# Depthwise convolution of a Mamba layer: two taps summed on VectorE, two as diagonal matmuls on TensorE

## The diff under test

VectorE computes the sum of the two oldest taps' products in fp32 and writes it as bf16 to a new buffer `old`; TensorE does the two newest taps with eight diagonal matmuls a pair and adds `old` with two identity matmuls. GpSimd builds eight diagonal blocks a pair in place of sixteen. In VectorE's program `old_taps(n+7)` stands between the two `ub` products of pair n, and the chunk's last one behind the last scan; ahead of the loop they stand among the weight casts.

```diff
@@ TensorE, conv(n)
-                    for j in range(4):
-                        col = ((half * 2 + hl) * 4 + j) * P
-                        i = e.matmul(psb[2 + half], diag[n % 2][:, col:col + P],
-                                     xcr[n % 2][:, half * 520 + 1 + j:half * 520 + 1 + j + TCM],
-                                     start=(hl == 0 and j == 0), stop=(hl == 1 and j == 3))
+                    for j in range(2):
+                        col = ((half * 2 + hl) * 2 + j) * P
+                        e.matmul(psb[2 + half], diag[n % 2][:, col:col + P],
+                                 xcr[n % 2][:, half * 520 + 3 + j:half * 520 + 3 + j + TCM],
+                                 start=(hl == 0 and j == 0), stop=False)
+            e.wait_ge(m_old, n + 1)
+            for half in range(2):
+                i = e.matmul(psb[2 + half], ident[:], old[n % 2][:, half * TCM:(half + 1) * TCM],
+                             start=False, stop=True)
             i.then_inc(m_cv, 1)
@@ ScalarE, xc_out(n), and GpSimd, taps(n), for n >= 2
+                e.wait_ge(m_old, n - 1)
@@ VectorE
+        def old_taps(n):
+            p = n % 8
+            e.wait_ge(m_xcev, n + 1)
+            e.wait_ge(m_diag, n + 1)
+            if n >= 2:
+                e.wait_ge(m_cv, n - 1)
+            for half in range(2):
+                ci = 2 * p + half
+                e.drain()
+                e.tensor_scalar(tmp[:], xcr[n % 2][:, half * 520 + 1:half * 520 + 1 + TCM],
+                                convw[:, 4 * ci:4 * ci + 1], None, op0=ALU.mult)
+                e.drain()
+                i = e.scalar_tensor_tensor(old[n % 2][:, half * TCM:(half + 1) * TCM],
+                                           xcr[n % 2][:, half * 520 + 2:half * 520 + 2 + TCM],
+                                           convw[:, 4 * ci + 1:4 * ci + 2], tmp[:],
+                                           op0=ALU.mult, op1=ALU.add)
+            i.then_inc(m_old, 1)
@@ VectorE, ahead of the loop
-        for g in range(1, 5):
+        w_cast(1)
+        for g in range(2, 5):
             w_cast(g)
+            old_taps(g - 2)
         m_stats(1)
         w_cast(5)
+        old_taps(3)
         m_rstd(1)
         m_norm(1, 0)
         m_norm(1, 1)
         w_cast(6)
+        old_taps(4)
         w_cast(7)
+        old_taps(5)
+        old_taps(6)
...
         m_evac(1, 3)
+        old_taps(7)
@@ VectorE, the loop
                 ub_out(n, 0)
+                if k + 1 < NKM and p >= 1:
+                    old_taps(n + 7)
                 ub_out(n, 1)
                 clip(n)
...
                 scan(n)
+            if k + 1 < NKM:
+                old_taps(8 * k + 15)
@@ GpSimd, taps(n)
-            one = bass.AP(ident[:].tensor, ident[:].offset, [row, [0, 16], [1, P]])
-            w = whl[:, 16 * p:16 * (p + 1)]
-            each = bass.AP(w.tensor, w.offset, [list(w.ap[0]), [1, 16], [0, P]])
-            e.tensor_mul(blocks(diag[n % 2][:], 0, P, 16, P), one, each).then_inc(m_diag, 1)
+            one = bass.AP(ident[:].tensor, ident[:].offset, [row, [0, 8], [1, P]])
+            w = whl[:, 8 * p:8 * (p + 1)]
+            each = bass.AP(w.tensor, w.offset, [list(w.ap[0]), [1, 8], [0, P]])
+            e.tensor_mul(blocks(diag[n % 2][:], 0, P, 8, P), one, each).then_inc(m_diag, 1)
```

More of the change, by code:

```diff
@@ L84, in build_nc @@
     halo = sb("halo", BASE + 1216, 64, BF16)
-    whl = sb("whl", BASE + 1344, 128, BF16)
+    whl = sb("whl", BASE + 1344, 64, BF16)
     bns = sb("bns", BASE + 1632, 24, F32)
@@ L112, in build_nc @@
     ub = [sb(f"ub{i}", F0 + 155648 + i * 4096, 1024, F32) for i in range(2)]
-    diag = [sb(f"diag{i}", F0 + 163840 + i * 4096, 2048, BF16) for i in range(2)]
+    diag = [sb(f"diag{i}", F0 + 163840 + i * 2048, 1024, BF16) for i in range(2)]
+    old = [sb(f"old{i}", F0 + 167936 + i * 2048, 1024, BF16) for i in range(2)]
     xcr = [sb(f"xcr{i}", F0 + 172032 + i * 2080, 1040, BF16) for i in range(2)]
@@ L122, in build_nc @@
     xt = [sb(f"xt{i}", F0 + 191040 + i * 4096, 1024, F32) for i in range(4)]
+    tmp = sb("tmp", F0 + 207424, 512, F32)
     win_stage = [sb(f"win_stage{i}", F0 + o, 2048, F32)
@@ L180, in build_nc @@
                                             S("m_xnt"))
+    m_old = S("m_old")
     m_xpe, m_ub, m_clip, m_scan, m_y, m_res = (S("m_xpe"), S("m_ub"), S("m_clip"), S("m_scan"),
@@ L1151, in dve_program @@
         for hl in range(2):
-            dst = blocks(whl[:], 4 * hl, 8, NCI, 4)
+            dst = blocks(whl[:], 2 * hl, 4, NCI, 2)
             if hl == 0:
-                e.tensor_copy(dst, blocks(convw[:], 0, 4, NCI, 4))
+                e.tensor_copy(dst, blocks(convw[:], 2, 4, NCI, 2))
                 e.drain()
             else:
-                e.tensor_sub(dst, blocks(convw[:], 0, 4, NCI, 4), blocks(whl[:], 0, 8, NCI, 4)
+                e.tensor_sub(dst, blocks(convw[:], 2, 4, NCI, 2), blocks(whl[:], 0, 4, NCI, 2)
                              ).then_inc(m_init, 1)
```

## The program it belongs to

```python
xz = x @ W_in                                  # 2048 x 1024 per core, W_in 1024 x 4096
xc, z = jnp.split(xz, 2, axis=-1)
xt = conv_general_dilated(xc^T, conv_w, window_strides=(1,), padding=[(3, 0)],
                          feature_group_count=D_INNER)   # conv_w: 2048 channels x 4 taps
u = silu(xt^T)
xp = u @ W_x
dt_raw, B_raw = jnp.split(xp, 2, axis=-1)
dt = clip(softplus(dt_raw @ W_dt + b_dt), 0.0001, 1.0)
ub = u * (B_raw @ W_Bp)
h[t] = h[t-1] * (1 - dt[t]) + ub[t]
y = (h + D_param * u) * silu(z)
return y @ W_out
```

## Baseline

| what | value |
|---|---|
| time, median of 3 runs | 2004.5 us (1979.66 to 2036.32) |
| profiled execution: its own time / span | 1990.7 us / 1989.2 us |
| busy in the span: TensorE, VectorE, ScalarE, GpSimd | 91%, 35%, 24%, 12% |
| all convolution matmuls (L434), 512 of them | 125.8 us busy |
| GpSimd's diagonal builds (L1240), 32 of them | 115.1 us busy, 3596 ns each |
| 150 to 250 us: busy TensorE, VectorE; granted clock | 97.40 us, 37.72 us; 0.81 |
| 350 to 450 us: busy TensorE, VectorE; granted clock | 93.07 us, 47.17 us; 0.98 |
| 600 to 650 us: busy TensorE, VectorE; granted clock | 27.58 us, 14.34 us; 0.81 |

### One profiled run, no edit

The page is one execution under the profiler, slowest core; times in us unless marked ns, Lnnn a source line. Parts: engine busy times, 40 slices in busy tenths (PEclk is TensorE's granted clock), DMA queues, the critical chain, the costliest instruction groups (busy, mean ns, idle before and its releaser), DMA issues.

```text
span 1989.2 us, 22921 instructions; the slowest of 8 cores (1961.4 to 1989.2 us)
## 1 busy us (share of the span) xinstructions
PE 1818.1 (91%) x8600; PEld 819.9 (41%) x8600; DVE 690.9 (35%) x1057; ACT 474.3 (24%) x591; POOL 244.7 (12%) x235
## 2 busy tenths in 40 slices
PE   4999999999865699999999969988978999999999
PEld 2433434433322344444444434444534444444444
DVE  5264256365362331322312136344313123131111
ACT  1355156165260120211201101132212012021010
POOL 2645136154020000000000100000000000000000
PEclk9988889999978799999999979998989999999999
DMA  8875345444405701111110272333191020210101
GB/s 263 147 113 85 85 85 85 97 90 64 146 24 184 248 23 64 43 34 73 43 64 22 37 167 93 106 128 127 63 329 53 32 75 22 80 45 25 64 1 53
DMA packets 48523, 178.11 MB, mean 90 GB/s; under 512 B 6399, under 2 KB 6655, under 8 KB 46112
## 3 DMA queue, kind: packets, MB, share of 16 engines
q1 hardware_dynamic: 34560, 115.50, 17.8%
q0 software_dynamic: 5792, 31.79, 11.2%
q10 hardware_dynamic: 8064, 29.36, 3.9%
HBM read 174.87 MB, written 52.43 MB: 114 GB/s over the span
## 4 chain that ended last, share of the span: by engine, by line
PE 78%; DVE 7%; DMA 6%; issue 3%; ACT 3%; DVEq 2%; SPq 1%; POOL 0%; ACTq 0%; POOLq 0%
PE ps_s L562 32%; PE ps_s L585 15%; PE ps_s L395 8%; PE ps_s L483 6%; PE ps_s L434 5%; PE ps_s L695 3%; PE ps_s L624 3%; PE ps_s L612 3%; PE ps_s L653 3%; DMA wd<-wd_c 2%; DMA ar<-xs 2%; DVE bns L867 1%; DVE th L922 1%; DMA xr<-xs 1%; DVE ub L934 1%
## 5 line engine op out<-in xcount | busy, mean ns | idle before, releaser
L562 PE MATMUL ps_s<-fxnt,wgu 128*128 128x512 bf16 x3072 | 672.0, 381 | 18.6 <-DVE hsb L1038 15.3
L562 PEld LDWEIGHTS ps_s<-fxnt,wgu 128*128 128x128 bf16 x3072 | 301.0, 98 | 383.1 <-issue 27.7
L585 PE MATMUL ps_s<-wd,hsb 128*128 128x512 bf16 x1536 | 335.7, 381 | 0.0
L1038 DVE TENSOR_TENSOR hsb<-gs,ps_s 128x512 bf16<-128x512 f32 x192 | 131.8, 687 | 478.1 <-ACT gs L809 477.4
L809 ACT ACTIVATE gs<-ps_s 128x512 f32<-128x512 f32 x192 | 114.8, 598 | 751.1 <-PE ps_s L562 750.1
L395 PE MATMUL ps_s<-xnt,win 128*128 128x512 bf16 x1024 | 263.1, 416 | 2.4 <-ACT xcr L720 1.2
L585 PEld LDWEIGHTS ps_s<-wd,hsb 128*128 128x128 bf16 x1536 | 150.8, 98 | 183.0 <-issue 3.8
L395 PEld LDWEIGHTS ps_s<-xnt,win 128*128 128x128 bf16 x1024 | 102.4, 105 | 147.0 <-issue 78.5
L434 PE MATMUL ps_s<-xcr,diag 128*128 128x512 bf16 x512 | 125.8, 402 | 9.2 <-ACT u L729 9.2
L1022 DVE SCALAR_TENSOR_TENSOR xr<-ps_s,xr 128x512 f32<-128x512 f32 x64 | 41.2, 685 | 253.0 <-PE ps_s L585 253.0
L483 PE MATMUL ps_s<-wout,yb 128*128 128x512 bf16 x512 | 119.5, 397 | 4.8 <-POOL yb L1252 4.8
(11 more groups left out here) (97 smaller groups left out, 1163.7 us busy)
## 6 DMA issues: line engine op xcount, KB each, us to landing
xr<-xs SPq DMA_DIRECT2D x60, 512.0 KB, 3.9
wgu<-wgu_c SPq DMA_DIRECT2D x48, 512.0 KB, 11.3
xt<-x SPq DMA_DIRECT2D x24, 512.0 KB, 9.1
wgu_c<-wgu_i POOLq DMA_DIRECT2D x24, 512.0 KB, 7.0
wd<-wd_c SPq DMA_DIRECT2D x48, 256.0 KB, 6.7
ar<-xs SPq DMA_DIRECT2D x20, 512.0 KB, 5.0
win_stage<-w_in SPq DMA_DIRECT2D x8, 1024.0 KB, 13.7
xs<-xt SPq DMA_DIRECT2D x16, 512.0 KB, 2.6
```

Of the source, the lines that this page charges most:

```text
L562: i = e.matmul(psb[2 * (hi % 2) + gu], wgu[hi][:, col:col + P], fxnt[c % 2][:, dj * 512:(dj + 1) * 512], start=(dj == 0), stop=(dj == ND - 1))
L585: i = e.matmul(psb[4 + 2 * (tt % 2) + half], hsb[:, hi * 512 + tt * P:hi * 512 + (tt + 1) * P], wd[hi][:, half * 512:(half + 1) * 512], st ...
L1038: e.tensor_mul(hsb[:, hi * 512:(hi + 1) * 512], gs[hi % 2][:], psb[2 * (hi % 2) + 1]).then_inc(f_h, 1)
```

## Forecast, written ahead of the run

VectorE's chain, about 11.0 to 12 us a pair, was to bound the loop; terms of -8, 0, +6, -9, +12 and some -4 us left nothing clear, so 2001 us was predicted, range 1968 to 2038.

## On the chip

Slower: a run takes 3.0% more time than it did.

The kernel became slower: 2047.2 us median (2044.2 to 2050.2, four runs) against 1992.1 us median for the kernel before on the same chip (1978.7 to 2036.3, four runs). The ratio is 1.030, with a 95% interval of 1.020 to 1.040; it and the times of the experiments leave out the runs in the slower state that some executions show, here the one of 2036.3 us. The profiled execution took 2050.2 us, its span is 2048.6 us.

A forecast was written before the change was run, and what follows sets the result against it.

The forecast's parts named there:

- That VectorE, not TensorE, would set the pace: Chunk loop: TensorE's turn shrinks to about 11.9 or 9.9 us a pair, but VectorE needs about 11.0 to 12 us.
- forecast 9.9: TensorE's own turn per pair at full clock, with ten matmuls left of sixteen: about 9.9 us, from 11.22 us.
- 2.3 us with drains: New sums in VectorE's chain per pair: two products (0.3 to 0.4 us each) and two sums (0.72), 2.3 us.
- a forecast of 11.0: VectorE's work for one pair in the chunk loop, new sums included, before contention with GpSimd: about 11.0 us.
- 12 with some contention with GpSimd: VectorE's chain per pair, 12 us with contention; GpSimd's diagonal build halves but its gate multiplication follows right behind the outputs.
- its way to come out slower: New products held by GpSimd as the clip was: 2 us more in 24 pairs, 2050 us; slower by over 2% 0.13's counterpart, 0.19.
- were to gain 4 us, lose 4 and lose 10: Loops of three chunks: first -8 us, second stays, third +6, each with about 4 us more at its end.
- The first chunk's gain: First chunk's loop, where the clock is held down (13.56 us a pair): about 1 us gained a pair, -8 us.
- Ahead of the loop 9 us were to be saved: Ahead of the loop, eight convolutions save 1.3 us each, -9 us.
- The chunks' ends: End of three chunks: last convolution waits for sums behind the last scan, about 4 us more each, +12 us.
- The 4 us that the clock was to return: TensorE's clock: being held down less returns some 4 us of the whole time.

## Review

### Why the prediction was wrong

The main cause of the slowdown is that GpSimd's two products, the gate and the diagonals, hold VectorE's new product and sum, those of a pair's first half, for 3.2 us in each pair: they last until GpSimd's instruction is over. They stand in VectorE's chain (its work for one pair in order, with its waits), and with them that chain takes 14.5 us a pair, where TensorE took 11.2 before, and sets the pace. With GpSimd's products cut to a few columns the changed kernel fell from 2047 to 1975 us, and the kernel before, cut the same way, from 1981 to 1957 us: about 48 of the 66 us go with the products. Of the 18 that remain, 13 lie in the first chunk's loop, where the gate was still multiplied. In the chunk 2 loop the cut returned 22.8 us to the changed kernel and 3.6 us to the one before, a difference of 19.2 us, and the change had cost that loop 19.0 us.

- **That VectorE, not TensorE, would set the pace was right.** TensorE's convolution fell from 3.6 to 2.3 us a pair as forecast. With the sums and GpSimd's products both cut, the pace was 9.9 to 10.1 us (forecast 9.9), and the chunk 2 loop took 86.6 us, against 96.3 us in the kernel before with the products cut: that saving exists, but the changed kernel shows none of it.
- **The sums' own work was sized well.** Forecast were 2.3 us with drains; the instructions took 2.5 us where nothing held them, and the chain without holds, with GpSimd's products cut, 11.3 us, against a forecast of 11.0. This work alone uses up TensorE's saving: 11.3 us is the pace that TensorE had before.
- **The step that failed is VectorE's chain of "12 with some contention with GpSimd".** That allowed about 1 us a pair; 3.2 us were measured, 1.43 behind the gate and 1.75 behind the diagonals, and the pace was 14.5 us. The forecast had named the mechanism and a price, 2 us a pair more and 2050 us in all, as its way to come out slower, and gave slower a chance of 0.19. That its 2050 us lie so near the 2047 measured is in part luck: they start from a time before of 2004.5 us and count gains in the first chunk and ahead of the loop that did not come. VectorE's clip, held to 3.82 us beside a diagonal build, stood in the profile before. The order of the work also said when it would happen: the sums start 0.7 us behind the outputs, 0.5 us after GpSimd starts the gate, which the diagonals follow. A forecast that walked one pair along GpSimd's row would have put both holds into the chain.
- **The loops of the first three chunks, with their ends, were to gain 4 us, lose 4 and lose 10; they lost 14.4, 19.7 and 19.0.** In the second and third the loss goes, but for 1 to 4 us in the second, when GpSimd's products are left out of both kernels. In the first only the diagonals were left out; the pace fell from 14.4 to 12.7 us, and what the gate's hold costs there is read from that pace, not from a run without it.
- **The first chunk's gain rested on one core's clock.** The forecast took its pace of 13.56 us from the profiled core, whose granted clock was 0.81 there. On six of the eight cores of that execution the clock of that stretch was higher (0.97 or 0.98 from 150 to 250 us), and the loop took 105.2 to 108.7 us instead of 113.5: the 8 us had no ground on them, and against them the change lost about 20 us.
- **Ahead of the loop 9 us were to be saved and 2.5 were lost.** The matmuls did shrink (with the sums cut to four columns the loop began at 94.4 us instead of 100.7), but TensorE waited three times for a sum there, 3.35, 3.07 and 1.72 us.
- **The chunks' ends were sized about right in sum**: the last two convolutions of a chunk took 4.2, 5.3 and 1.0 us longer, where the forecast had 4 each for the last one's wait for sums behind the scan.
- **The 4 us that the clock was to return came on the profiled core, not on most, and were lost elsewhere.** From the first chunk's output projection to the next loop core 1 took 39.2 us before, at a granted clock of 0.81, and the core profiled after took 33.7; but cores 2 to 7 took 32.1 to 32.3 us before. In chunk 2 the mean granted clock fell from 0.98 to 0.89; where the clock was read behind one of TensorE's waits it was 0.50, the lower of its two levels. VectorE's chain shows no wait for TensorE in the pair that was read, so this stretches TensorE's turn there and not the pace.

That the sums were in a bad place is only half of it. Moved behind the clip, where VectorE waits for ScalarE, they gave 1.011 of the time before (0.999 to 1.022), better than the 1.030 but no gain: one hold stayed, and the wait that they filled had hidden part of a later chunk's statistics. How the 3.2 us divide shows in the pace: 14.4 to 14.5 us with both of GpSimd's products, 12.7 with the gate alone and 11.3 with neither. What each is worth in the whole time was not measured by runs of their own.

### What to carry to other kernels

Work that is moved from a full engine to one that is 35% busy is free only if it stays out of that engine's chain: add up the chain of one turn, with its waits, before looking at the share. Where VectorE and GpSimd both work on SBUF, lay one turn of both side by side and, for instructions like those held here, price an overlap at the rest of GpSimd's instruction, however small VectorE's own is. And before a gain is counted from a stretch at a lower clock, look whether the other cores show it.

### What the runs showed of the hardware

The length of a hold didn't depend on the size of the held instruction: a VectorE product of 128x4 took 0.23 us alone and 1.67 to 1.73 us beside a GpSimd product, while one of 128x512 took 0.49 us alone and 1.92 us held. Each ended within 0.3 us of GpSimd's instruction. A hold can go the other way: a diagonal build of GpSimd that is recorded 0.06 us behind a VectorE sum took 2.44 us instead of 1.89, and in another pair with the same lead the sum took 2.50 us instead of 0.75.
